# Two attention layers over eight images: the megabyte loads are issued from ScalarE's queue

### What is the reference?

```python
def _L0_conv_ref(x, norm_w, norm_b, qkv_w, qkv_b, proj_w, proj_b):
    ...
    xn = group_norm(x, norm_w, norm_b)
    qkv = jnp.einsum('oc,bchw->bohw', qkv_w, xn).reshape(B, 3 * C, T) + qkv_b[None, :, None]
    qkv = qkv.reshape(B * heads, 3 * ch, T)
    q, k, v = jnp.split(qkv, 3, axis=1)
    scale = 1.0 / math.sqrt(math.sqrt(ch))
    w = jnp.einsum('bct,bcs->bts', q * scale, k * scale)
    w = jax.nn.softmax(w.astype(jnp.float32), axis=-1).astype(qkv.dtype)
    a = jnp.einsum('bts,bcs->bct', w, v)
    h = a.reshape(B, C, H, W)
    h = jnp.einsum('oc,bchw->bohw', proj_w, h) + proj_b[None, :, None, None]
    return x + h

def _L1_conv_ref(x, gn_gamma, gn_beta, q_w, q_b, k_w, k_b, v_w, v_b, proj_w, proj_b):
    ...
    scores = jnp.einsum('bci,bcj->bij', q, k) * scale
    attn = jax.nn.softmax(scores, axis=-1)
    out = jnp.einsum('bcj,bij->bci', v, attn).reshape(b, c, h, w)
    out = conv1x1(out, proj_w, proj_b)
    return x + out
```

### What does the change do?

The code of the seven loads leaves the program of the sync engine and becomes a function in that of ScalarE, called at the end of each slot, with the same waits and the same semaphores. The turns and all other transfers stay where they were. Within a slot the sync queue had the `wide` loads ahead of the statistics chunks and the x loads behind them.

```diff
@@ program of the sync engine
-                    if s == WU_LOAD and has_l1(b):
-                        sp.wait_ge(piece_done, PIECE_NO[("g", b - 1, 1, CT - 1)] + 1)
-                        sp.dma_start(wide[:, :], scratch_wide[1]).then_inc(wu_loaded, DMA_INC)
...
                     if s in STAT_LOADS and b >= 0 and has_next(b):
                         load_chunk(b + 1, STAT_LOADS[s])
-                    if s in X_LOADS and b >= 0 and has_next(b):
...
-                    if s in Y_LOADS and has_l0(b):
...
@@ program of ScalarE
+                def loads_of_a_megabyte(b, s):
+
+                    if s == WU_LOAD and has_l1(b):
+                        act.wait_ge(piece_done, PIECE_NO[("g", b - 1, 1, CT - 1)] + 1)
+                        act.dma_start(wide[:, :], scratch_wide[1]).then_inc(wu_loaded, DMA_INC)
+                    if s == WM_LOAD and has_l1(b):
+                        act.wait_ge(piece_done, PIECE_NO[("proj", b - 1, 1, CT - 1)] + 1)
+                        act.dma_start(wide[:, :], scratch_wide[0]).then_inc(wm_loaded, DMA_INC)
+                    if s == WP_LOAD and has_l0(b):
+                        if has_l1(b):
+                            act.wait_ge(piece_done, PIECE_NO[("u", b - 1, TT - 1)] + 1)
+                        act.dma_start(wide[:, :], scratch_wide[2]).then_inc(wp_loaded, DMA_INC)
+                    if s in X_LOADS and b >= 0 and has_next(b):
+                        h = X_LOADS[s]
+                        act.wait_ge(z32_done, z_rows(0, b, CT * h + CT))
+                        if has_l1(b):
+                            act.wait_ge(scores_done, unit_no(1, b - 1, CT * h + CT - 1) + 1)
+                        act.dma_start(xin_v[:, h], of_batch(x, b + 1)[:, :, cols_of(h)]).then_inc(x_loaded[h], DMA_INC)
+                    if s in Y_LOADS and has_l0(b):
+                        h = Y_LOADS[s]
+                        if has_l1(b):
+                            act.wait_ge(y_stored[h], b * 2 * DMA_INC)
+                        act.dma_start(x1[:, :, cols_of(h)], of_batch(x, b)[:, :, cols_of(h)])\
+                          .then_inc(resid_loaded[h], DMA_INC)
+
...
                         if piece in RESID_NO:
                             scale_proj(piece)
+                    loads_of_a_megabyte(b, s)
```

### What did one profiled run look like?

The page is one execution under the profiler, slowest core; times in us unless marked ns, Lnnn a source line. Parts: engine busy times, 40 slices in busy tenths (PEclk is TensorE's granted clock), DMA queues, the critical chain, the costliest instruction groups (busy, mean ns, idle before and its releaser), DMA issues.

```text
span 2945.8 us, 60964 instructions
## 1 busy us (share of the span) xinstructions
PE 2638.4 (90%) x25216; PEld 1647.7 (56%) x25216; DVE 1535.5 (52%) x2848; ACT 1822.3 (62%) x2576; POOL 1729.5 (59%) x1236
## 2 busy tenths in 40 slices
PE   8487699998999998998999989998999988998787
PEld 6345454665556655665646655566546655466345
DVE  4245465456644655456645656456645566445313
ACT  1277677566765667557775677656775667655431
POOL 0277769447764668447784568646684568635420
PEclk7589899999999999999999999999999999999899
DMA  5189897789877998679877897878877797678312
GB/s 190 58 154 202 160 181 154 140 144 190 151 145 145 175 167 154 137 153 185 156 148 143 168 160 147 169 134 170 173 148 146 154 180 144 126 131 163 80 39 63
DMA packets 1332373, 436.46 MB, mean 148 GB/s; under 512 B 1252608, under 2 KB 1301888, under 8 KB 1328640
## 3 DMA queue, kind: packets, MB, share of 16 engines
q1 hardware_dynamic: 1332096, 432.56, 74.3%
HBM read 107.40 MB, written 23.07 MB: 44 GB/s over the span
## 4 chain that ended last, share of the span: by engine, by line
PE 68%; POOL 9%; ACT 7%; DVE 4%; DMA 4%; issue 3%; ACTq 0%; POOLq 0%; SPq 0%
PE work L738 37%; PE work L814 11%; PE scores L738 10%; PE scores L767 8%; POOL probs_hl L1159 5%; DMA probs_t<-probs_hl 4%; ACT probs L913 3%; PE work L789 2%; ACT probs_hl L927 2%; DVE small L993 2%; POOL nat L1164 1%; POOL x_z L1195 1%; ACT z_staging L965 1%; ACT staging L944 1%; POOL att_u L1170 1%
## 5 line engine op out<-in xcount | busy, mean ns | idle before, releaser
L1159 POOL TENSOR_TENSOR probs_hl<-probs,probs_hl 128x1024 f16<-128x1024 f32 x512 | 1095.9, 2147 | 70.3 <-ACT probs_hl L927 69.4
L993 DVE TENSOR_REDUCE small<-scores 128x1 f32<-128x1024 f32 x576 | 700.9, 1217 | 675.9 <-PE scores L767 355.0
L913 ACT ACTIVATE probs<-scores,small 128x1024 f32<-128x1024 f32 x576 | 688.6, 1196 | 538.2 <-DVE small L998 529.2
L927 ACT ACTIVATE probs_hl<-probs 128x1024 f16<-128x1024 f32 x512 | 535.6, 1046 | 41.6 <-DMA probs_t<-probs_hl 37.7
L767 PE MATMUL scores<-nat 64*128 64x512 f16 x3072 | 389.1, 388 | 109.0 <-ACT probs L913 93.7
L1170 POOL TENSOR_TENSOR att_u<-pv_staging,att_u 128x256 f16<-128x256 f32 (+1 forms) x171 | 91.9, 548 | 617.1 <-DVE pv_staging L1034 574.5
L814 PE MATMUL work<-probs_t,nat 128*64 128x256 f16 x6144 | 385.0, 285 | 56.3 <-DMA probs_t<-probs_hl 56.2
L814 PEld LDWEIGHTS work<-probs_t,nat 128*64 128x64 f16 x6144 | 359.7, 116 | 64.4 <-issue 53.9
L738 PE MATMUL work<-probs_t,att_u 128*128 128x128 f16 x6144 | 357.0, 220 | 32.5 <-POOL att_u L1164 16.0
L738 PE MATMUL work<-z,wqkv_pair 128*128 128x512 f16 x1536 | 356.4, 384 | 27.7 <-DVE pv_staging L1034 14.9
L738 PEld LDWEIGHTS work<-probs_t,att_u 128*128 128x128 f16 x6144 | 346.4, 98 | 58.3 <-issue 33.8
(11 more groups left out here) (114 smaller groups left out, 2468.7 us busy)
## 6 DMA issues: line engine op xcount, KB each, us to landing
wide<-w_wide SPq DMA_DIRECT2D x24, 1024.0 KB, 6.1
xin_g<-x SPq DMA_DIRECT2D x16, 1024.0 KB, 6.6
wqkv_pair<-w_pairs SPq DMA_DIRECT2D x32, 512.0 KB, 4.7
x_z<-x SPq DMA_DIRECT2D x16, 1024.0 KB, 6.6
y<-x_z SPq DMA_DIRECT2D x32, 512.0 KB, 3.9
z_staging<-x SPq DMA_DIRECT2D x56, 256.0 KB, 3.8
probs_t<-probs_hl SPq DMA_TRANSPOSE x576, 4.5
wqkv_pair<-w_pairs SPq DMA_DIRECT2D x32, 256.0 KB, 3.8
```

Of the source, the lines that this page charges most:

```text
L913: nc.scalar.activation(probs32[k % P32_SLOTS], scores[:, k % BANKS0, :, :].rearrange("p a t -> p (a t)"), ACT.Exp, bias=exp_bias[:, k % BA ...
L927: nc.scalar.activation(probs_hi[k % BOTH_SLOTS], probs32[k % P32_SLOTS], ACT.Copy, scale=scale)\
L993: v.tensor_reduce(neg_max[:, k % BANKS0:k % BANKS0 + 1], scores[:, k % BANKS0, :, :], AX.XY, ALU.max, negate=True).then_inc(neg_max_done, 1)
L1159: g.tensor_tensor(probs_lo[k % BOTH_SLOTS], probs32[k % P32_SLOTS], probs_hi[k % BOTH_SLOTS], ALU.subtract).then_inc(lo0_done, 1)
```

### How long did it take before?

| what | value |
|---|---|
| median time | 2951.17 us (2946.75 to 2951.81) |
| the profiled execution | 2947.57 us, its span 2945.8 us |
| PE busy | 2638.4 us (90%) |
| ACT busy | 1822.3 us (62%) |
| POOL busy | 1729.5 us (59%) |
| DVE busy | 1535.5 us (52%) |
| queue q1, all transfers of the program | 432.56 MB, 74.3% of 16 engines |
| turns `probs_t<-probs_hl` | 576, median 4.5 us from issue to landing |
| loads `wide<-w_wide` | 24 of 1024 KB, median 6.1 us |
| loads `xin_g<-x` | 16 of 1024 KB, median 6.6 us |
| loads `x_z<-x` | 16 of 1024 KB, median 6.6 us |

### What did the forecast say?

The prediction took TensorE to bound the kernel, with 68% of the span. It added 15 us for issues on ScalarE, took off 5 us for the rings, +10 us: 2961 us, slower by 0.3%, range 2943 to 2982 us.

### Faster or slower?

Change in run time: +0.48%.

The changed kernel takes 2961.78 us (median of 7 runs, 2959.35 to 2970.58) against 2950.04 us for the kernel before beside it: ratio 1.0048, 95% interval 1.0034 to 1.0063. It is 0.5% slower, 14.2 us by the ratio and 11.7 us by the medians.

What follows compares the result with a forecast made beforehand.

Steps and rivals of the forecast that it cites:

- the waits in front of the loads were given nothing: Waits ahead of the moved loads in ScalarE's program: they name events ScalarE has mostly passed already, so they cost nothing.
- The term of 15 us for issues that come through ScalarE: Around the turn of the period: four issues of 0.77 us in eight periods, 25 us, 60% taken, 15 us slower.
- The term of 5 us gained: Turns on the sync queue no longer stand in one ring behind a megabyte; few follow a load, so 5 us allowed.
- Relief of the sync queue is worth nothing by itself: Seven issues a period leave the sync queue, which lies off the path: removing them buys nothing by itself.

### Why was the prediction right in time and wrong in its cause?

The measured time, 2961.78 us, is what was forecast (2961 us, slower), and that is luck: the cause that cost 14.7 us was put at nothing, and the sum got its slowdown from a term of 15 us for issues in ScalarE's stream. With all seven loads still issued by ScalarE, and one of them a slot earlier, the kernel was as fast as before.

- **The main cause.** The changed kernel is slower because one load of the seven, that of the u weights, starts too late. ScalarE's program issues it at the end of slot 24, behind the staging of a piece that TensorE has yet to make. The issue came 9.9 us before TensorE was ready for these weights and now comes 3.2 us before, while the data take 5.0 us to land. So TensorE waits for them in all eight periods, 18.5 us where it waited 5.0 us, once, before. With this load alone on ScalarE's queue the kernel was slower by 0.50% (14.7 us), with it alone put back on the sync queue it stood at 1.0001 of before, and issued one slot earlier on ScalarE's queue at 1.0008, where seven of the eight waits are gone.
- **The step that failed: the waits in front of the loads were given nothing, since they name events that ScalarE has mostly passed.** It was worth +14.7 us. The first half is true and the second does not follow. The named wait does not set the start of a load on an engine that works in order; everything ahead of it in that program does, here the staging of slot 24. The prediction asked when ScalarE would be held up by a load, and never when the load would be held up by ScalarE. In the stretch of the trace of before that was read for it, 1370 to 1720 us, stand the issue of this load at 1506.18 us and its first reader at 1516.06 us: 9.9 us of lead, against 6.4 us median to landing, leave 3.5 us, and a slot here is about 4.7 us (338 us for 72).
- **The term of 15 us for issues that come through ScalarE.** It was four issues a period of 0.77 us, eight periods, 60% of them. Two sizes were off. An issue was priced at 0.77 us from what the sync queue showed, where turns stand ahead of it; on ScalarE's queue it took 0.33 to 0.44 us. And 54 issues of small stores, added to the kernel before in the same places, made it 7.7 us slower, half of the term, with the traffic of the stores in it. The Trainium skill, page "DMA: Bandwidth & Descriptors", section "Issuing engines are not separate DMA queues", says that starting transfers from several engines saves only the sequencer's time to start them. The traces agree that the issue is the small thing: 54 of them at about 0.36 us make 19 us of 2959 us.
- **The term of 5 us gained, because turns no longer stand behind a megabyte in one ring.** The direction was right and the size too small. With the four loads of x and of the residual alone on ScalarE's queue the kernel was 0.28% faster (8.3 us), and TensorE waited 49.3 us for the turns of layer 0 in place of 56.2 us. In the whole change this gain is not left: there it waited 57.4 us for them. A ring of its own is not shown to be the reason: the residual load of slot 68, behind which the waits shrank from 20.0 to 12.2 us, also started 1.6 to 2.6 us sooner against the moment at which TensorE is ready for the turn. The same section of the Trainium skill, page "DMA: Bandwidth & Descriptors", also says that transfers from different engines interleave on the same 16 DMA engines. The traces show them in flight together: in the first period a turn issued at 338.06 us and an input load issued at 339.84 us on the other queue landed 0.3 us apart, the turn after 9.46 us.
- **Relief of the sync queue is worth nothing by itself.** This was not shown. With six loads off that queue and the u load back on it, the time was that of before, but in it a gain of 8.3 us and a loss of 8.5 us offset each other.
- **The sum.** The u load alone gives +14.7 us, the four loads of x and of the residual alone -8.3 us. Moving the other two `wide` loads on top of those four took the time from 0.9972 to 1.0001 of before, +8.5 us. Together that is +14.9 us, each part with the cost of its own issues in it, and the whole change is +14.2 us by its ratio. In the trace of the changed kernel the same terms stand as waits of TensorE: 13.5 us more for the u weights, 7.9 us less for the second turn behind the residual load of slot 68, and 7.8 us more for the first turn behind that of slot 56. Of these 7.8 us, 5.1 us are one wait in the first period, 10.8 us for 5.7 us. It was 10.2 to 10.8 us in the three kernels that had the four loads and the other two `wide` loads on ScalarE's queue, and 4.9 to 6.0 us in the five others. How those two loads delay that turn stays open.

### What carries over to other kernels?

When a load is moved to another engine's program, ask what stands ahead of it there, and compare its new start with its first reader: the lead less the time to land is all the room there is, here 3.5 us. Place it right behind the event that frees its buffer, not at the end of a slot that holds another wait. Test a change of several like parts one part at a time: here one of seven cost 14.7 us and four of them brought 8.3 us, which the change as a whole hides.

### What did the runs show of the hardware that was not expected?

The time that an issue holds a queue depends on what that queue has in front of it. In the kernel before, 22 of the 24 loads of `wide` were issued within 0.1 us of the issue ahead of them and held the sync queue for 0.57 to 1.32 us; the two that came after 22 us and more without an issue held it for 0.33 and 0.34 us. On ScalarE's queue all 24 took 0.33 to 0.35 us.

A turn near a megabyte load lands late, and a queue of its own for the load does not spare it. In the kernel before, on one queue, the turns issued up to 2.1 us behind a load of x or of the residual landed in 6.9 to 9.8 us; with these loads alone on ScalarE's queue, turns near them landed in up to 10.9 us. The median of all turns is 4.5 and 4.6 us.

In the first period of the changed kernel this was worst. The timeline of its sync queue, and TensorE's wait there before and after:

```profile
338.06 20.84 SPq L649 DMA_TRANSPOSE probs_t<-probs_hl  x4
```

```profile
341.50 4.72 PE L814 MATMUL work<-probs_t,nat 128*64 128x256 f16 x48 [5.73 <-DMA probs_t<-probs_hl]
```

```profile
347.66 5.33 PE L792 MATMUL work<-probs_t,nat 128*64 128x256 f16 x48 [10.82 <-DMA probs_t<-probs_hl]
```

In the first row stand four turns; one of them, issued at 341.53 us beside the input load of the other queue, held the sync queue for 5.54 us, against a median of 2.08 us for all 576, and TensorE waited 10.8 us for the turn ahead of it, where the same wait was 5.7 us in the kernel before. The input load on the other queue is not enough to explain it: with the loads of x and of the residual alone on ScalarE's queue the same wait was 4.9 us. In later periods the changed kernel's wait at this place was 2.6 us or less.
